# Four passes of an attention kernel, written out in place of an engine loop

**Trace summary.** The page is one execution under the profiler, slowest core; times in us unless marked ns, Lnnn a source line. Parts: engine busy times, 40 slices in busy tenths (PEclk is TensorE's granted clock), DMA queues, the critical chain, the costliest instruction groups (busy, mean ns, idle before and its releaser), DMA issues.

```text
span 1071.9 us, 16817 instructions
## 1 busy us (share of the span) xinstructions
PE 1025.9 (96%) x5272; PEld 850.4 (79%) x5272; DVE 689.3 (64%) x1406; ACT 728.4 (68%) x1375; POOL 562.2 (52%) x450
## 2 busy tenths in 40 slices
PE   6799999999998999999998999999999999999997
PEld 5668888788887888878887888878888888887875
DVE  6957756576655766466654766657666576756664
ACT  3447777676866667676874767767776776767764
POOL 2878373673636725386444846367364772637000
PEclk9899999999999999999999999999999999999999
DMA  5110100010000110011000010001000010000000
GB/s 188 40 40 21 40 20 1 20 41 30 12 2 22 40 30 11 1 40 40 11 10 18 25 40 20 2 20 40 20 21 1 30 31 30 11 1 21 20 20 20
DMA packets 33677, 28.21 MB, mean 26 GB/s; under 512 B 1840, under 2 KB 26928, under 8 KB 33584
## 3 DMA queue, kind: packets, MB, share of 16 engines
q1 hardware_dynamic: 32336, 25.43, 8.0%
q10 hardware_dynamic: 1248, 1.62, 0.4%
HBM read 24.95 MB, written 2.10 MB: 25 GB/s over the span
## 4 chain that ended last, share of the span: by engine, by line
PE 85%; DVE 7%; ACT 4%; issue 3%; DMA 0%; DVEq 0%; ACTq 0%
PE turn L1141 11%; PE proj L999 7%; PE proj L1001 7%; PE proj L1000 7%; PE ctx L1171 6%; PE score L1027 6%; PE ctx L1175 6%; PE ctx L971 6%; PE ctx L1173 6%; PE score L1029 6%; PE score L1028 6%; PE ctx L972 5%; PE ctx L973 5%; ACT probs_odd L556 1%; DVE ctx_lo L696 1%
## 5 line engine op out<-in xcount | busy, mean ns | idle before, releaser
L696 DVE TENSOR_TENSOR pT_lo<-turn,pT_hi 128x512 fp32r<-128x512 f32 x288 | 194.9, 687 | 153.0 <-ACT pT_hi L655 152.3
L655 ACT ACTIVATE pT_hi<-turn 128x512 fp32r<-128x512 f32 x288 | 165.1, 594 | 101.7 <-PE turn L1141 101.1
L718 DVE TENSOR_REDUCE neg_max<-score 128x1 f32<-128x128 f32 (+7 forms) x256 | 194.0, 758 | 8.7
L999 PE MATMUL proj<-xT_hi,w_hi 128*128 128x512 f32 x372 | 150.5, 405 | 3.5 <-DVE xT_lo L696 1.9
L1001 PE MATMUL proj<-xT_hi,w_lo 128*128 128x512 f32 x372 | 147.4, 396 | 0.0
L1000 PE MATMUL proj<-xT_lo,w_hi 128*128 128x512 f32 x372 | 147.1, 395 | 0.0
L1027 PE MATMUL score<-kT_hi,qT_hi 128*128 128x512 f32 (+2 forms) x384 | 137.2, 357 | 9.8 <-ACT probs_odd L556 7.6
L431 POOL TENSOR_TENSOR wo_lo<-stage,wo_hi 128x512 fp32r<-128x512 f32 x30 | 39.1, 1312 | 190.0 <-DVE wo_hi L734 190.0
L1171 PE MATMUL ctx<-pT_hi,v_hi 128*128 128x512 f32 x288 | 130.5, 453 | 3.4 <-DVE pT_lo L696 2.6
L1029 PE MATMUL score<-kT_hi,qT_lo 128*128 128x512 f32 (+2 forms) x384 | 131.7, 343 | 0.0
L1028 PE MATMUL score<-kT_lo,qT_hi 128*128 128x512 f32 (+2 forms) x384 | 131.2, 342 | 0.0
(11 more groups left out here) (99 smaller groups left out, 2108.5 us busy)
## 6 DMA issues: line engine op xcount, KB each, us to landing
stage<-wq SPq DMA_DIRECT2D x32, 256.0 KB, 2.8
stage<-wo SPq DMA_DIRECT2D x32, 256.0 KB, 2.6
acc<-x SPq DMA_DIRECT2D x4, 512.0 KB, 6.4
stage<-wk SPq DMA_DIRECT2D x8, 256.0 KB, 2.7
stage<-wv SPq DMA_DIRECT2D x8, 256.0 KB, 2.9
out<-acc SPq DMA_DIRECT2D x8, 256.0 KB, 2.0
cos_sb<-cos_t ACTq DMA_DIRECT2D x1, 512.0 KB, 5.4
sin_sb<-sin_t ACTq DMA_DIRECT2D x1, 512.0 KB, 6.2
```

The source lines that it names most:

```text
L696: return dve.tensor_tensor(out_lo, src_ps, hi.bitcast(F32), ALU.subtract)
L718: dve.tensor_reduce(neg_max[:, h:h + 1], o, AX.X, ALU.max, negate=True).then_inc(max_done, 1)
L999: pe.matmul(o[:, :], w_hi[:, unit, k, :], xT_hi[:, k, cols], start=(k == 0), stop=False)
```

**Starting point.**

| What | Value |
|---|---|
| Time, median of 3 runs | 1069.55 us (1068.68 to 1071.3) |
| Time of the profiled execution | 1073.73 us |
| Span of the profiled execution | 1071.9 us |
| TensorE matmul busy | 1025.9 us, 96% |
| TensorE weight load busy | 850.4 us, 79% |
| ScalarE busy | 728.4 us, 68% |
| VectorE busy | 689.3 us, 64% |
| GpSimd busy | 562.2 us, 52% |
| Mean granted clock of TensorE | 0.992 |
| Chain that ended last, by engine | PE 85%, DVE 7%, ACT 4%, issue 3% |
| DMA traffic | 28.21 MB, of it 0.79 + 0.37 MB instructions |

**Computes.**

```python
H, G, D, HID = 32, 8, 128, 512
q = hidden_states @ Wq + bq        # 32 heads
k = hidden_states @ Wk + bk        # 8 heads
v = hidden_states @ Wv + bv
q = _rope(q, pos)
k = _rope(k, pos)
scores = jnp.einsum('bgrsd,bgtd->bgrst', qg, k) / jnp.sqrt(jnp.float32(D))
scores = jnp.where(causal[None, None, None], scores, jnp.finfo(scores.dtype).min)
probs = jax.nn.softmax(scores, axis=-1)
ctx = jnp.einsum('bgrst,bgtd->bgrsd', probs, v)
...
return ctx @ Wo + bo
...
low = jnp.einsum('bsd,hrd->bshr', x, A)
out = jnp.einsum('bshr,hor,bsh->bso', low, B, scores)
...
x = x + attn(xn) + ffn(xn)
```

**Modification.** The loop over the first three passes is replaced, in the streams of all five engines, by a loop of the program that builds the kernel. It writes the passes out one behind the other. The pass number is then a constant wherever it was a register. The body of a pass is the same. The diff for one engine, which is repeated for the others:

```diff
-            with pe.Fori(0, PASSES - 1) as it:
-                one_pass(it, False)
-            one_pass(PASSES - 1, True)
+            for it in range(PASSES):
+                one_pass(it, it == PASSES - 1)
```

More of the change, by code:

```diff
@@ L406, in one_pass @@
                         load_wo(it * PAIR + gl + 1, h)
-            with sp.Fori(0, PASSES - 1) as it:
-                one_pass(it, False)
-            one_pass(PASSES - 1, True)
+            for it in range(PASSES):
+                one_pass(it, it == PASSES - 1)
             for i in range(NT):
@@ L511, in one_pass @@
                             rope(it, *job, cos=staged(it, *job))
-            with pool.Fori(0, PASSES - 1) as it:
-                one_pass(it, False)
-            one_pass(PASSES - 1, True)
+            for it in range(PASSES):
+                one_pass(it, it == PASSES - 1)
         @block.scalar
@@ L686, in one_pass @@
                     softmax_at(n + 3)
-            with act.Fori(0, PASSES - 1) as it:
-                one_pass(it, False)
-            one_pass(PASSES - 1, True)
+            for it in range(PASSES):
+                one_pass(it, it == PASSES - 1)
         @block.vector
@@ L957, in one_pass @@
                     softmax_at(n + 2)
-            with dve.Fori(0, PASSES - 1) as it:
-                one_pass(it, False)
-            one_pass(PASSES - 1, True)
+            for it in range(PASSES):
+                one_pass(it, it == PASSES - 1)
         @block.tensor
```

**After the run.** Change in run time: -0.85%.

The kernel with all passes written out takes 1061.29 us (median of 5 executions, 1060.97 to 1063.68), beside 1071.3 us for the kernel before on the same chip (1068.68 to 1073.19). The medians differ by 10.0 us. The ratio of the means is 0.9915, with a 95% interval of 0.9895 to 0.9935; that is 9.1 us less, between 7.0 and 11.2 us (1071.3 x 0.0085, x 0.0065 and x 0.0105).

A forecast was written before the change was run, and what follows sets the result against it. TensorE, busy for 96% of the span, was taken to bound the kernel. Taking off 7.6 us for two jumps and 1 us for constants gave 1061.0 us, 8 times in 10 between 1058.2 and 1063.8 us.

The forecast's parts named there:

- the change counts only where it touches TensorE's own stream: Whole kernel: TensorE is busy 96% of the span, its chain holds 85% of the time, so only its stream matters.
- Two jumps at 2.2 + 1.6 us: TensorE, end of first and second pass: each jump costs 2.2 us idle plus 1.6 us slower first half, 7.6 us in all.
- Constants in place of registers: Waits in six half passes of the looped passes: constants instead of registers could give 2.4 us, taken as 1 us.
- The feared late arrival of a longer straight program: Six half passes: TensorE lacks instructions once in each, 3.8 us apiece, 23 us, giving 1084 us; chance of slower 0.02.

**Why the prediction was right, and where a term was off.**

The main cause of the gain is that TensorE no longer jumps back twice. In the loop it stood still for 2.04 and 2.12 us at the two jumps, and then ran for some microseconds at a lower granted clock (0.76 over the 7 us around each). With the passes written out but the pass number still in a register, TensorE had no idle time at the starts of passes, and the stretch from the first output product to the last took 981.57 us, against 989.56 us with loops and 979.40 us with the full change. The jumps are 7.99 of the 10.16 us in these traces; the other 2.17 us are register arithmetic in the streams of the other four engines.

Point by point:

- TensorE bounds the kernel, so the change counts only where it touches TensorE's own stream. For the jumps this is shown but for 1.25 us: with TensorE's loop alone kept, it still stood 2.13 and 2.19 us at the jumps. With TensorE alone written out, that idle was gone, and the jumps of the other engines, VectorE's above all, cost it only 0.68 and 0.57 us. For the registers the step was wrong: the whole 2.17 us come from streams other than TensorE's, as told below.
- Two jumps at 2.2 + 1.6 us, 7.6 us in all. The missing jumps measured 7.99 us, so this was right to 0.4 us. The 2.2 us were not what the timeline had, 2.04 and 2.12 us. The steps of the kernel before that hold the jumps took 14.46 and 14.59 us, against 10.65 us after the change: 3.81 and 3.94 us, of which 1.77 and 1.82 us are not idle time. One reservation remains: most of this second part is the lower clock behind the idle time, and it is not a fixed price. In the run with TensorE's loop alone the clock fell at the first jump (granted clock 0.76 over 7 us, matmuls 0.41 to 0.43 us apart) and not at the second (1.00, 0.23 us apart). The jumps cost 3.68 and 2.44 us there. The Trainium skill, TensorE: Matmul & The Clock Gate, section "Wait — 56ns, not 53.3ns?" of Part 1, has back-to-back matmuls of 512 columns start 426.7 ns apart at 1.2 GHz and 215.7 ns apart at 2.4 GHz. The trace agrees at the lower clock, with 0.43 us; at the higher one it has 0.23 us, and the measurement decides.
- What the idle is. The prediction did not say. With the jump announced at the top of each turn and nothing else changed, both idle times vanished. At each unannounced jump the instruction queue of TensorE moved a pair of 16 KB packets 3.4 to 3.6 us apart, where otherwise one comes about every 20 us, and a straight kernel has no such pair. This points to a fetch of the instructions at the target. But in the run with TensorE's loop alone the first packet was in 0.36 us after the idle time began, 1.77 us before it ended, so how the 2 us are made up stays open. The Trainium skill, Runtime: NRT & Kernel Launch, section Instruction fetch mechanics, says that a taken branch to code outside the small window of loaded instructions forces a fetch of the target before execution goes on. The packets at the jumps, and the absence of the idle time once the jump is announced, agree with it.
- Constants in place of registers, put at 1 us. This is the term that was mis-sized: it measured 2.17 us (981.57 - 979.40). The last pass of the kernel before held the better figure, 0.4 us for each of six half passes or 2.4 us, and the prediction discounted it. All of it lies in engines other than TensorE: with registers in TensorE's stream alone, and its jumps taken off, the stretch was 979.38 us, the same as with none. VectorE and ScalarE stand in the chain transpose, high part, low part, product, by which later starts there would reach TensorE; which engine's registers cost how much was not tried.
- The feared late arrival of a longer straight program, 23 us, did not come. After the change the timeline of TensorE has no "issue" idle at all, and less was moved as instructions than before (0.69 + 0.25 MB against 0.79 + 0.37 MB).

The time of 1061.0 us against 1061.29 us measured is closer than the steps behind it, and that is luck. The sum took 8.6 us off a base of 1069.55 us, a median of three; with two more executions the median is 1071.3 us, and 15 others had 1071.01 us. The base was 1.5 to 1.8 us low and the gain on the stretch 1.6 us short (10.16 against 8.6), and the two errors cancel. The preamble adds a spread of its own: in six traces of six kernels the same first output product starts between 73.08 and 76.30 us, late in those three where the granted clock in the stretch from 16 to 24 us is 0.79 and not 1.00.

**What to carry to other kernels.**

Before pricing a loop on the engines, look at its second turn in the timeline of the engine that sets the time: "issue" idle ahead of the first instruction there is the price of the jump, and a turn that falls through into straight code shows what it is without. Add what the clock loses behind the idle, but as something that may or may not happen: it came behind three of the four such idle times traced here. A loop with few long turns is worth writing out for this alone, if the last turn is already straight and shows no stall. And register arithmetic is to be looked for in the engines that feed the busiest one, not only in that one.

**What was not expected of the hardware.**

- Naming the jump ahead took away 2.0 to 2.1 us of idle on TensorE at each of two jumps, but the same kernel had a new 2.17 us of "issue" on VectorE in the pass behind the loop, with an instruction packet moved in during it, and TensorE waited 1.19 us. Whether the announcement causes it stays open.
- Two idle times of nearly the same length on TensorE, 2.13 and 2.19 us in one execution of the kernel in which TensorE alone keeps its loop, had different consequences: a granted clock of 0.76 over the 7 us around the first, and 1.00 around the second.
- With TensorE alone straight, VectorE's jump kept it idle for 2.39 us, where it has 1.74 us of idle time anyway. Only the 0.6 us between the two showed, and ScalarE's jump hid but for 0.08 us. What ScalarE's jump takes by itself can't be read from that.
